# Moving a state-space kernel's routing steps and norm moments from VectorE to ScalarE, GpSimd and TensorE

**Trace summary.** How to read it: one execution, slowest core, us unless ns; L and a number is a source line. 1 busy time by engine, 2 the same in 40 slices (tenths; PEclk the granted TensorE clock), 3 DMA queues, 4 the chain that set the end, 5 groups by cost and what they waited for, 6 DMA issues and landing times.

```text
span 686.7 us, 11065 instructions
## 1 busy us (share of the span) xinstructions
PE 590.8 (86%) x3612; PEld 456.3 (66%) x3612; DVE 598.3 (87%) x1020; ACT 362.7 (53%) x694; POOL 484.5 (71%) x292
## 2 busy tenths in 40 slices
PE   4779998997999799979996999699967776988993
PEld 2366766775677577747774777477746664788993
DVE  4088999999999999999999999999999899576672
ACT  3564864493549354835483548355823230575662
POOL 1387489786898689868986898689875773254563
PEclk9889999999899989998999899989997986999997
DMA  5320331052005200520052005200420333243330
GB/s 176 152 111 1 124 112 43 1 201 77 1 32 200 78 3 28 202 78 9 24 201 77 8 24 202 77 10 24 184 78 0 108 122 110 89 140 111 96 95 16
DMA packets 24949, 58.84 MB, mean 86 GB/s; under 512 B 3118, under 2 KB 17458, under 8 KB 20800
## 3 DMA queue, kind: packets, MB, share of 16 engines
q1 hardware_dynamic: 21376, 50.39, 21.1%
q0 software_dynamic: 3088, 7.39, 3.1%
q10 hardware_dynamic: 432, 0.40, 0.2%
HBM read 49.46 MB, written 9.22 MB: 85 GB/s over the span
## 4 chain that ended last, share of the span: by engine, by line
PE 42%; DVE 30%; issue 13%; POOL 6%; ACT 4%; DMA 3%; DVEq 1%; SPq 0%; POOLq 0%; ACTq 0%
PE dv L511 17%; DVE dv L935 16%; PE bank L392 8%; DVE prod L954 6%; PE ysum L522 4%; POOL big L1280 2%; DVE slot_i L1023 2%; PE bank L402 2%; PE ysum L640 2%; PE dv L626 2%; PE bank L413 2%; PE bank L420 2%; POOL out L1385 1%; DMA out<-x_in,gate_z 1%; ACT abs_p L739 1%
## 5 line engine op out<-in xcount | busy, mean ns | idle before, releaser
L511 PE MATMUL dv<-big,xcT 128*128 128x129 f32 (+1 forms) x2048 | 285.0, 293 | 61.2 <-DVE prod L954 61.1
L511 PEld LDWEIGHTS dv<-big,xcT 128*128 128x128 f32 x2048 | 263.2, 203 | 105.6 <-DVE prod L954 76.0
L935 DVE TENSOR_TENSOR_SCAN dv<-dv,a_bar 128x512 f32<-128x512 f32 x256 | 312.2, 1220 | 18.1 <-ACT a_bar L781 9.8
L781 ACT ACTIVATE a_bar<-dt,neg_a 128x512 f32<-128x512 f32 x256 | 170.6, 715 | 62.5 <-DVE dv L935 61.4
L954 DVE SCALAR_TENSOR_TENSOR prod<-dv,inv_a,big 128x512 f32<-128x512 f32 x256 | 185.4, 724 | 0.2 <-POOL prod L1294 0.2
L1280 POOL TENSOR_TENSOR big<-pack,bc_T 128x2064 f32<-128x2064 f32 x32 | 117.5, 3675 | 22.1 <-DVE bc_T L923 22.0
L1300 POOL TENSOR_TENSOR prod<-prod 128x1024 f32<-128x1024 f32 x31 | 73.3, 2364 | 35.4 <-DVE prod L954 35.0
L1307 POOL TENSOR_TENSOR prod<-prod 128x1024 f32<-128x1024 f32 x31 | 73.0, 2356 | 25.1 <-DVE prod L954 24.2
L1294 POOL TENSOR_TENSOR prod<-prod 128x1024 f32<-128x1024 f32 x31 | 73.1, 2359 | 19.4 <-DVE prod L954 18.2
L392 PE MATMUL bank<-xn_pad,pack 128*128 128x512 f32 x128 | 60.4, 606 | 0.8 <-ACT xn_pad L701 0.8
L522 PE MATMUL ysum<-prod,pack 128*128 128x512 f32 x124 | 60.2, 608 | 0.0
(11 more groups left out here) (169 smaller groups left out, 736.9 us busy)
## 6 DMA issues: line engine op xcount, KB each, us to landing
big<-c_scratch SPq DMA_DIRECT2D x32, 1024.0 KB, 4.8
big<-experts_d SPq DMA_DIRECT2D x8, 578.0 KB, 4.8
x_in<-x_d SPq DMA_DIRECT2D x8, 256.0 KB, 5.2
x_res<-x_d SPq DMA_DIRECT2D x8, 256.0 KB, 4.8
xcT<-rows_d SPq DMA_DIRECT2D x15, 129.0 KB, 2.1
skip<-rows_d SPq DMA_DIRECT2D x15, 129.0 KB, 2.1
gate_z<-rows_d SPq DMA_DIRECT2D x10, 129.0 KB, 2.1
rows_d<-pad POOLq DMA_DIRECT2D x1, 1032.0 KB, 10.7
```

Of the source, the lines that this page charges most:

```text
L511: last = nc.tensor.matmul(to[:, j * P:j * P + w], xcT[p][:, j, h * P:(h + 1) * P], delta[:, s, j, 0:w], start=(j == 0), stop=(j == TILES - 1),
L781: nc.scalar.activation(a_bar[(2 * s + h) % RING][:, :], dt[p][:, h, :], ACT.Exp, scale=neg_a[:, at:at + 1]).then_inc(abar_ready, 1)
L935: nc.vector.tensor_tensor_scan(to, to, a_bar[(2 * s + h) % RING][:, :], 0.0, ALU.add, ALU.mult).then_inc(scanned, 1)
```

**Timings so far.**

- time, median of 3: 689.48 us (689.02 to 690.01)
- the profiled execution's own time: 688.56 us
- its span: 686.7 us
- mean granted TensorE clock: 0.943
- busy: TensorE, VectorE, ScalarE, GpSimd: 590.8, 598.3, 362.7, 484.5 us
- one steady batch (VectorE's cast of the slots starts at 303.77 and again at 372.02 us): 68.3 us
- the scan, 256 times: 1,220 ns each
- the product with C, 256 times: 724 ns each
- chain that ended last, by engine: PE 42%, DVE 30%, issue 13%, POOL 6%, ACT 4%, DMA 3%

**Task.**

```python
def _layernorm(x, axis=-1, eps=1e-05):
    m = jnp.mean(x, axis=axis, keepdims=True)
    v = jnp.var(x, axis=axis, keepdims=True)
    return (x - m) / jnp.sqrt(v + eps)

# attn: xz = x @ in_proj_w.T + in_proj_b; conv over 4 taps; silu; x_dbl; softplus dt
    def step(h, inp):
        xt, dtt, Bt, Ct = inp
        A_bar = jnp.exp(dtt[..., None] * A)
        B_bar = (A_bar - 1.0) / safe_A * Bt[:, None, :]
        h = A_bar * h + B_bar * xt[..., None]
        y = jnp.einsum('bds,bs->bd', h, Ct) + D * xt
        return (h, y)
    y = jnp.swapaxes(ys, 0, 1) * jax.nn.silu(z)
    return y @ out_proj_w.T + out_proj_b

# ffn
    logits = x @ Wr + br
    idx = jnp.argmax(logits, axis=-1)
    probs = jax.nn.softmax(logits, axis=-1)
    gates = jnp.take_along_axis(probs, idx[..., None], axis=-1)[..., 0]
    ...
        y = h @ W2[ei] + b2[ei]
        out = out + y * (gf * mask)[:, None]

x = x + attn(_layernorm(x))
x = x + ffn(_layernorm(x))
```

**Change tried.**

- First norm, batches 2 and on: mean and squares about it are taken by ScalarE (a copy and a square, each with a running sum) at steps 13 and 15 of the body before, and x is loaded two batches ahead. GpSimd turns the sums into mean and variance. Batches 0 and 1 keep VectorE's moments.
- Residual: TensorE adds x into the output projection's bank by a matmul with the identity. ScalarE copies the bank out with the sum and then takes the squares. The last batch keeps VectorE's moments.
- B and C: ScalarE copies them out of PSUM and GpSimd multiplies them.
- Routing: the router's bias comes from a matmul, the sum of exponentials from ScalarE's exponential, and the cast of the slots, the token numbers and their step go to GpSimd.
- The turn of the second norm's output moves to TensorE's step 12, behind the turn of B times C, and to bank 1.

```diff
@@ sync
             def body(b, p, first=False, last=False):
-                if not last:
-                    load_x(b + 1, 1 - p)
+                if b + 2 < NB:
+                    load_x(b + 2, p)
...
@@ tensor
             def out_proj(t, n):
...
+                pe.wait_ge(res_ready, t + 1)
+                nc.tensor.matmul(bank[1][:, :], ident, x_res[:, :, :].rearrange("p j d -> p (j d)"),
+                                 start=True, stop=False, skip_group_check=True)
...
-                                                out_w[:, h, :], start=(h == 0), stop=(h == H - 1))
+                                                out_w[:, h, :], start=False,
+                                                stop=(h == H - 1 and j == TILES - 1), skip_group_check=True)
...
-                    if t is not None and s == (9 if last else 11):
-                        turn_xn2(t, n)
                     if n is not None and s == 11:
                         turn_xc(n, 1)
                     if n is not None and s == 12:
-                        turn_bc(n, t)
+                        turn_bc(n)
+                    if t is not None and s == (9 if last else 12):
+                        turn_xn2(t, n)
...
@@ scalar
+            def sums1(n, p):
+                act.wait_ge(x_loaded, 16 * (n + 1))
+                if n > 2:
+                    act.wait_ge(mean1_ready, n - 2)
+                for j in range(TILES):
+                    last = nc.scalar.activation(unused(1, 0, j), x_in[p][:, j, :], ACT.Copy, accum_out=sum1[:, j:j + 1])
+                last.then_inc(sum1_ready, 1)
+
+            def squares1(n, p):
+                act.wait_ge(mean1_ready, n - 1)
+                if n > 2:
+                    act.wait_ge(part1_ready, n - 2)
+                for j in range(TILES):
+                    last = nc.scalar.activation(unused(1, 1, j), x_in[p][:, j, :], ACT.Square, bias=neg_m1[:, j:j + 1],
+                                                accum_out=sq_sum1[:, j:j + 1])
+                last.then_inc(square1_ready, 1)
+
+            def residual_sums(t):
+                act.wait_ge(out_done, t + 1)
...
+                for j in range(TILES):
+                    last = nc.scalar.activation(row[:, j, DM:2 * DM], bank[1][:, j * DM:(j + 1) * DM], ACT.Copy,
+                                                accum_out=sum2[:, j:j + 1])
+                last.then_inc(x1_ready, 1)
+
+            def squares2(t):
+                act.wait_ge(mean2_ready, t + 1)
...
+                for j in range(TILES):
+                    last = nc.scalar.activation(unused(0, 1, j), row[:, j, DM:2 * DM], ACT.Square,
+                                                bias=neg_m2[:, j:j + 1], accum_out=sq_sum2[:, j:j + 1])
+                last.then_inc(square2_ready, 1)
...
+            def copy_bcT(n):
+                act.wait_ge(xdbl_turned, n + 1)
...
+                nc.scalar.activation(bc_T[:, :, :], frm, ACT.Copy).then_inc(bcT_ready, 1)
...
-                nc.scalar.activation(expd[:, :, :], shifted[:, :, :], ACT.Exp).then_inc(expd_ready, 1)
+                for j in range(TILES):
+                    last = nc.scalar.activation(expd[:, j, :], shifted[:, j, :], ACT.Exp, accum_out=zsum[:, j:j + 1])
+                last.then_inc(expd_ready, 1)
...
+                    if t is not None and s == (7 if last else 8):
+                        residual_sums(t)
                     if n is not None and s == 8:
                         copy_xdbl(n)
...
+                    if n is not None and s == 11:
+                        copy_bcT(n)
                     if n is not None and s == 10:
                         softplus_exp(n)
                         copy_xcT(n, 1 - p, 0)
                         softplus_log(n)
+                        if t is not None:
+                            squares2(t)
                     if n is not None and s == 11:
                         copy_xcT(n, 1 - p, 1)
+                        if t is not None:
+                            normalise2(t)
                     if n is not None and s == 12:
                         copy_bc(n)
+                        if t is not None:
+                            copy_xn2T(t)
+                    if b + 2 < NB and s == 13:
+                        sums1(b + 2, p)
+                    if b + 2 < NB and s == 15:
+                        squares1(b + 2, p)
...
@@ vector
-                nc.vector.tensor_tensor(logit[:, :, :], logit[:, :, :], spread(const("b_r")), ALU.add).then_inc(route, 1)
...
-                nc.vector.tensor_copy(slot_i[:, :], slot[:, :]).then_inc(placed, 1)
                 dve.wait_ge(expd_ready, t + 1)
-                nc.vector.tensor_reduce(zsum[:, :], expd[:, :, :], AX.X, ALU.add).then_inc(placed, 1)
-                dve.wait_ge(placed, 9 * t + 6)
                 nc.vector.reciprocal(row[:, :, 2 * DM], zsum[:, :]).then_inc(placed, 1)
-                nc.vector.tensor_copy(row[:, :, :].bitcast(I32)[:, :, 2 * DM + 1], token[:, :]).then_inc(placed, 1)
-                dve.wait_ge(placed, 9 * t + 8)
-                nc.vector.tensor_scalar(token[:, :], token[:, :], float(L), None, ALU.add).then_inc(placed, 1)
...
-                    if t is not None and s == (7 if last else 8):
-                        residual(t)
-                    if t is not None and s == (8 if last else 9):
-                        residual_moments(t)
...
-                    if n is not None and s == 0:
-                        statistics(n, q)
+                    if first and s == 0:
+                        statistics(1, 1)
                     if t is not None and s == 3:
                         finish_y(t, q)
-                    if n is not None and s == 11:
-                        copy_bcT(n)
...
@@ gpsimd
             def rstd_2(t):
-                pool.wait_ge(mv2_ready, t + 1)
...
+                    pool.wait_ge(square2_ready, t + 1)
+                    nc.gpsimd.tensor_tensor(var2[:, :], sq_sum2[:, :], const("per_col"), ALU.mult).then_inc(part2_ready, 1)
+                    pool.wait_ge(part2_ready, t + 1)
+                    nc.gpsimd.tensor_tensor(var2[:, :], var2[:, :], const("eps"), ALU.add).then_inc(var2_ready, 1)
...
+            def b_times_c(n):
+                pool.wait_ge(bcT_ready, n + 1)
...
+                nc.gpsimd.tensor_tensor(bc_mul[:, :, :], bc_T[:, :, 0:S], bc_T[:, :, S:], ALU.mult).then_inc(bcmul_ready, 1)
...
+                    nc.gpsimd.tensor_copy(slot_i[:, :], slot[:, :]).then_inc(slot_ready, 1)
...
+                    if t is not None and s == (8 if last else 9):
+                        mean_2(t)
                     if t is not None and s in (1, 5, 9):
                         build_delta(b, 1 + s // 4)
...
-                    if t is not None and s == (8 if last else 9):
+                    if t is not None and s == (9 if last else 10):
                         rstd_2(t)
+                    if b + 2 < NB and s == 14:
+                        mean_1(b + 2)
                     if n is not None and s == 11:
+                        b_times_c(n)
                         softplus_sum(n, 1 - p)
                     if n is not None and s == 12:
                         build_delta(n, 0)
```

More of the change, by code:

```diff
@@ L53 @@
         ("x_proj", H * (R + 2 * S)), ("dt_w", DI), ("dt_b", H), ("a_log_s", DI), ("out_w", H * DM), ("out_b", DM),
-        ("w_r", E), ("b_r", E)]
+        ("w_r", E), ("b_r", TILES * E)]
 AT, PACK_W = {}, 0
@@ L146, in program @@
         neg_m2, shift2 = sb("neg_m2", [P, TILES]), sb("shift2", [P, TILES])
+        sum1, sq_sum1, sum2, sq_sum2 = (sb(v, [P, TILES]) for v in ("sum1", "sq_sum1", "sum2", "sq_sum2"))
         xn, xn_pad = sb("xn", [P, TILES, DM]), sb("xn_pad", [P, TAPS - 1 + L])
@@ L239, in program @@
             sem("stats1"), sem("mv1_ready"), sem("var1_ready"), sem("rstd1_ready"))
+        sum1_ready, mean1_ready, square1_ready, part1_ready = (
+            sem("sum1_ready"), sem("mean1_ready"), sem("square1_ready"), sem("part1_ready"))
+        mean2_ready, square2_ready, part2_ready = sem("mean2_ready"), sem("square2_ready"), sem("part2_ready")
         shift1_ready, shift2_ready = sem("shift1_ready"), sem("shift2_ready")
@@ L258, in program @@
             sem("xn2_ready"), sem("xn2_turned"), sem("xn2T_ready"), sem("logit_done"))
-        route, expd_ready, rank_done, placed, scattered = (
-            sem("route"), sem("expd_ready"), sem("rank_done"), sem("placed"), sem("scattered"))
+        route, expd_ready, rank_done, placed, slot_ready, token_ready, token_moved, scattered = (
+            sem("route"), sem("expd_ready"), sem("rank_done"), sem("placed"),
+            sem("slot_ready"), sem("token_ready"), sem("token_moved"), sem("scattered"))
         pad_zero, padded, planned, w_loaded = sem("pad_zero"), sem("padded"), sem("planned"), sem("w_loaded")
@@ L319, in _ @@
             sp.dma_start(pack[:, TAPS_END:], pack_d[:, TAPS_END:]).then_inc(rest_loaded, 16)
+            load_x(1, 1)
             store_c(0, 0)
```

(122 more changed lines are left out.)

30 lines of the change are left out of this document (9 added, 21 removed).

**Outcome.** Run time stayed within half a per cent, down by 0.41%.

The changed kernel takes 689.03 us (median of 19 runs, 683.12 to 691.15) against 691.09 us for the kernel before (19 runs too): a ratio of 0.9959, with a 95% interval of 0.9941 to 0.9977. That is 0.2 to 0.6% less, where 664 us were forecast. The profiled execution has a span of 686.9 us.

What follows compares the result with a forecast made beforehand. VectorE was taken as the bound of a steady batch. A gain capped at 5.5 us less 1.5 to 2 coming back gave about 3.8 over six batches, 23, plus 2 for the second and last: 689.5 - 25 = 664 us, range 651 to 680.

Steps and rivals of the forecast that it cites:

- VectorE was the bound before: Steady batch of the kernel before: VectorE bounds it, busy 66.31 of 68.26 us, with TensorE at 61.71.
- 4.2 us of cast and moments at the head: Head of a batch: slot cast, eight moment instructions and token and sum steps leave VectorE's path, about 4.2 us.
- some 2 us of slow clock: Head of a batch: TensorE's half clock after its idle stretch should go too, some 2 us.
- 1.5 to 2 us a batch come back through GpSimd's queue: GpSimd's rstd for norm two waits for ScalarE's late squares, delaying B times C and next delta; 1.5 to 2 us lost.
- the queue's slip could also go past 5.5 us a batch: Slower case: GpSimd's queue starves TensorE ahead of the next batch and lowers its clock; about 695 us, slower chance 0.05.
- the clock is a gain at the head and no loss elsewhere: TensorE's clock: some 2 us gained at a batch's head; a fall elsewhere named only in the slower case, chance 0.05.
- TensorE's fuller middle hides part of the gain: Residual and B, C steps leave VectorE, but nearly full TensorE gets one 0.9 us matmul more; worth perhaps 0.5 us.
- the forecast's cap of 5.5 us: Steady batch: scans and products cannot be hidden, so the gain is capped at 5.5 us a batch.
- Six batches at 3.8 us: Net gain over the six steady batches: about 3.8 us each, 23 us in all.

**Why the prediction was wrong.**

**The main cause of the outcome.** The change freed VectorE and took a TensorE stop of 4.60 us out of the head of each batch, and put one of 3.79 us in at step 12 of its 16 steps. There GpSimd, which runs in order, waits 4.53 us for ScalarE's squares of the second norm, which ScalarE was told to do after the softplus. B times C stands behind that wait, so TensorE stops for 3.79 us and then runs at a granted clock of 0.50. A steady batch takes 68.25 us, as before. With nothing but those squares moved ahead of the softplus exponential, the stop is 0.48 and 0.71 us, the clock stays at 1.00, the batch takes 63.20 us and the kernel 660.07 us, against 692.18 for the kernel before on that chip: that order alone cost the change about 29 us (689.03 to 660.07; as ratios to the kernel before on the same chip, 0.9959 and 0.9523).

**That VectorE was the bound before, and what left it.** Right. VectorE was busy 66.31 of 68.26 us in a batch and is busy 60.13 now; its scans stood idle 18.1 us in the whole kernel before and stand idle 78.9 us now.

**That 4.2 us of cast and moments at the head leave the path, with some 2 us of slow clock.** The stop at the head did go. VectorE starts the next scan 0.18 us after the start of its last reduction, and TensorE no longer stops there and keeps its full clock (1.00 where it was 0.50). But the 2.33 us booked for the cast were a wait for GpSimd's running instruction. With that one cast moved away in the kernel before, the next cast took 2.15 us in its place, and the kernel took 693.72 us against 692.26. The changed kernel has neither cast there, nor the step of the token numbers, nor the moments; which of these had to go was not tried further. The Trainium skill, page SBUF — State Buffer, section Who interferes with whom, states that copy, cast and tensor_scalar can take the port pair that VectorE shares with GpSimd, and that the one that comes second is blocked until the other is through. The traces agree: each of the two casts, the one of the kernel before and the one that took its place, ended 0.02 us after GpSimd's product. The same section has tensor_reduce never contend, and the reduction of the exponentials' sum (0.17 us in the kernel with the cast moved) ran at 306.46 with GpSimd's addition and then its product under way.

**That 1.5 to 2 us a batch come back through GpSimd's queue.** This is the step that failed. The chain was named in the right order (softplus logarithm, squares, rstd, addition, B times C, softplus sum, and the delta, the operand with B in it of TensorE's scan-input matmuls), but it was not added up against the moment at which TensorE needs its result. The trace of the kernel before had what the sum takes (ScalarE's logarithm, the first and last step of GpSimd's rstd and its addition, TensorE's turn of B times C):

```profile
351.40 1.16 ACT L749 ACTIVATE soft<-sig,pack 128x1024 f32<-128x1024 f32 x1
```

```profile
344.64 0.20 POOL L1265 TENSOR_TENSOR var<-mv,pack 128x4 f32<-128x4 f32 x1 [1.26 <-DVE mv L980]
...
346.06 0.20 POOL L1272 TENSOR_TENSOR shift<-neg_m,rstd 128x4 f32<-128x4 f32 x1
...
349.94 2.37 POOL L1300 TENSOR_TENSOR prod<-prod 128x1024 f32<-128x1024 f32 x1 [1.19 <-DVE prod L954]
```

```profile
355.21 0.60 PE L466 MATMUL bank<-pack,bc_mul 128*16 128x128 f32 x4
```

The logarithm ends near 352.6. Four squares at 0.41 us (a pass of the same size in that trace) are 1.6 us, the rstd of norm two 1.6 (344.64 to 346.26), the addition 2.4. As an estimate from these rows B times C starts near 358.2, and TensorE turns it at 355.2: some 3 us late. In the changed kernel it started at 358.14, and TensorE was there at 354.73. The stop is 3.8 us, and the half clock behind it costs more. From the end of the scan inputs ahead of the stop to the start of the router's matmuls TensorE takes 8.9 us (354.73 to 363.63) in the changed kernel and 4.1 (340.14 to 344.22) with the squares first. The stops in it are 3.79 against 0.48 + 0.71 us, a difference of 2.6; the other 2.2 are the same matmuls at half clock. Together that is 4.8 of the 5.05 us between 68.25 and 63.20. So the term of 1.5 to 2 us a batch measured 5.05. Of the two things that TensorE was said to wait for, B times C held it and the delta, though 5.8 us late, never did.

**That the queue's slip could also go past 5.5 us a batch, starve TensorE and turn its clock down, to about 695 us (a slower kernel had a chance of 0.05).** This comes nearest to what happened. The softplus sum and the delta slipped by 5.8 us and the clock did fall, but TensorE was held at step 12 by B times C, and not ahead of the next batch, and the kernel took 689.03 us.

**That the clock is a gain at the head and no loss elsewhere.** The fall of the clock was priced where a stop went away, and where a new one came only in that unlikely case. In the kernel with B times C alone back on VectorE, two batches of one execution with the same program took 65.10 us at a granted clock of 1.00 and 69.87 us at 0.93.

**That TensorE's fuller middle hides part of the gain.** TensorE's middle is full: over 40.30 us of the batch it is busy for 40.30, and VectorE for 37.09. Even so, with the squares first it still takes 63.20 us, near the 62.8 that the forecast's cap of 5.5 us would give. The added matmul is not what kept the time.

**The sum.** Six batches at 3.8 us should have given 23 us. Four intervals between the gate products (VectorE's product with the gate, once a batch) stayed at 68.2 to 68.3 us. The one between the sixth and the seventh gate product fell by 2.0 us (70.26 to 68.27), where a cast of the kernel before that took 3.41 us is gone, and the last one fell by 1.1 us. The first grew by 0.4, and the tail gave 3.2 us back.

**What to carry to other kernels.**

When work moves to another engine, write down for each engine the order in which it will run the things around it, and add up the new chain to the clock time at which the next engine needs its result: here some 3 us of lateness, which rows of the kernel before could show, cost 29 us in six batches together with the slow clock behind the stop. Put a short item that others wait for (four squares, 1.6 us) ahead of long ones that nobody waits for yet. If an instruction takes far longer than its size asks, look at what ran beside it before booking its time as a saving: moving it alone may hand the wait to the next one.

**What the runs showed of the hardware.**

- A cast of 128x4 took 0.14 to 0.17 us on VectorE with GpSimd's additions and products out of the way, and in the kernel before 2.33 us six times, each time until GpSimd's product had ended. Once there, after the cast of the slots, the next cast met GpSimd's delta and took 3.41 us (VectorE, then GpSimd, kernel before):

```profile
511.09 3.41 DVE L1028 CAST row<-token 128x4 int32<-128x4 f32 x1
```

```profile
510.80 3.67 POOL L1280 TENSOR_TENSOR big<-pack,bc_T 128x2064 f32<-128x2064 f32 x1
```

- Stops of like size did not always bring the same clock. With B times C alone back on VectorE, TensorE stopped for norm two's output four times between 200 and 480 us, for 2.46 us each time; two of those batches went through at a granted clock of 1.00 (65.10 us each), one at 0.93 (69.87) and one at 0.97 (65.93).
- A sum taken along with a ScalarE pass costs an instruction of its own of about 0.19 us behind each pass; part of it overlaps, so a square of 128x128 came every 0.39 us (352.29, 352.68, 353.06).
